# Second attention: output product to another bank, state product and key transposes later in a step, sums turned back behind the second energies

## The edit

The output product writes bank 1 and not bank 2, so that the next key product but one for that bank waits for the add into X. On TensorE the transposition of the keys goes behind the first gather, the state product to the end of the step, and the transposes of the sums behind the second energies. VectorE's mask of the state goes to the start of the next step, behind the add into X. ScalarE copies the second energies before the totals, and the keys by token after the heads. The two transposes of a step swap banks, and GpSimd's transfers 4 and 5 stand behind other events.

```diff
--- before.py
+++ after.py
@@ -807,8 +807,12 @@
                     pe.wait_ge(x_lo_here, i + 1)
                 if n >= 1:
                     pe.wait_ge(act_done, 2 * NTILES + NC1 * (n - 1) + c + 1)
+                elif c == 1:
+                    pe.wait_ge(x_new, NG)
                 elif c == 2:
-                    pe.wait_ge(x_new, NG)
+
+                    pe.wait_ge(kv1_ready, NG)
+                    pe.wait_ge(tot_here, NG)
                 product(bank[c], i, c * P).then_inc(up_done, 1)
 
             def down1(n):
@@ -871,6 +875,8 @@
                 pe.wait_ge(xT_ready, NG + columns_before(1, g + LEAD))
                 if g >= 1:
                     pe.wait_ge(u1_ready, g)
+                if g >= 3:
+                    pe.wait_ge(x_new, g - 2)
                 pe.matmul(bank[1], w_attn1[:, C:2 * C], flat(xTg(g)), start=True, stop=True).then_inc(k1_done, 1)
 
             def v_of(g):
@@ -942,9 +948,13 @@
                 m.then_inc(av_done, 1)
 
             def output1(y):
+
+                pe.wait_ge(u1_ready, min(y + 3, NG))
+                if y >= 1:
+                    pe.wait_ge(x_new, y)
                 pe.wait_ge(uo_ready, y + 1)
                 for i in range(GT):
-                    m = pe.matmul(bank[2][:, i * C:(i + 1) * C], uo1[y % 2][:, i * P:(i + 1) * P], wo1s, start=True, stop=True)
+                    m = pe.matmul(bank[1][:, i * C:(i + 1) * C], uo1[y % 2][:, i * P:(i + 1) * P], wo1s, start=True, stop=True)
                 m.then_inc(y1_done, 1)
 
             pe.wait_ge(out_ready, NTILES)
@@ -962,8 +972,6 @@
                 if has_sums(1, step):
 
                     pe.wait_ge(kv1_ready, min(g, NG))
-                    if y >= 1:
-                        pe.wait_ge(x_new, y)
                     if step in LOGITS[1]:
                         m = logits_by_columns(1, step, P)
                     if last:
@@ -980,43 +988,40 @@
                     tile_table(1, 3)
                 if new:
                     v_of(g)
+                if old:
+                    energies(e, 1)
                 if has_sums(1, step):
                     pe.wait_ge(sums_here, sums_upto(1, step))
                     if last:
                         sums_to_rows(2, 0, 1).then_inc(ss_done, 1)
                     if step in LOGITS[1]:
                         sums_to_rows(2, P, len(LOGITS[1][step])).then_inc(logits_done, len(LOGITS[1][step]))
-                if old:
-                    energies(e, 1)
                 if new:
                     u_of(g)
-
-                    if last:
-                        pe.wait_ge(tot_here, y + 1)
-                    elif g >= 1:
-                        pe.wait_ge(kv1_ready, g)
-                    if step in LOGITS[1]:
-                        pe.wait_ge(logits_here, NG + logits_before(1, step + 1))
-                    keys_by_token(g)
                 if old:
                     from_state(e)
                     gather(e, 0)
                 if new:
-                    state1(g)
+
+                    if last:
+                        pe.wait_ge(tot_here, y + 1)
+                    if step in LOGITS[1]:
+                        pe.wait_ge(logits_here, NG + logits_before(1, step + 1))
+                    if g >= 1:
+                        pe.wait_ge(kv1_ready, g)
+                    keys_by_token(g)
                 for k, n in enumerate(COLUMNS[1].get(step, ())):
 
-                    pe.wait_ge(u1_ready, g + 1)
+                    pe.wait_ge(v1_ready, g + 1)
                     if k == 1:
-                        pe.wait_ge(v1_ready, g + 1)
-                    transposes(1, n, 1 - k)
+                        pe.wait_ge(u1_ready, g + 1)
+                    transposes(1, n, k)
                 if last:
-
-                    if new:
-                        pe.wait_ge(kv1_ready, g + 1)
-                    pe.wait_ge(tot_here, y + 1)
                     output1(y)
                 if old:
                     gather(e, 1)
+                if new:
+                    state1(g)
 
 
             for n in range(NTILES + 1):
@@ -1456,7 +1461,7 @@
                 r = rms[:, y % 2, :, :]
                 dve.wait_ge(y1_done, y + 1)
                 for i in range(GT):
-                    m = dve.scalar_tensor_tensor(X[:, GT * y + i, :], bank[2][:, i * C:(i + 1) * C], r[:, 3, i:i + 1],
+                    m = dve.scalar_tensor_tensor(X[:, GT * y + i, :], bank[1][:, i * C:(i + 1) * C], r[:, 3, i:i + 1],
                                                  X[:, GT * y + i, :], ALU.mult, ALU.add)
                 m.then_inc(x_new, 1)
 
@@ -1467,6 +1472,8 @@
                 new, old, last = 0 <= g < NG, 0 <= e < NG, 0 <= y < NG
                 if 0 <= x < NG:
                     add_attention1(x)
+                if old:
+                    state1(e)
                 if new:
                     elu_plus_one(q1_exp, g, 0, e1[0], q1[g % 2], q1_max)
                 if old:
@@ -1769,22 +1774,22 @@
                 if new:
                     minus_exp(k1_done, g, 1, e1[1], k1_max, k1_exp)
                     tanh1(v1_done, g, 0, th1[0], v1_ready, v1_tanh)
+                if old and not masked_by_dve(e):
+                    copy_energies(e, 1)
                 if last:
                     totals(y)
                 if step in LOGITS[1]:
                     keep_logits(1, step)
-                if old and not masked_by_dve(e):
-                    copy_energies(e, 1)
                 if new:
                     queries1(g)
                     tanh1(u1_done, g, 1, th1[1], u1_ready, u1_tanh)
-                    keys_by_token(g)
                 for n in COLUMNS[1].get(step, ()):
                     normalise(1, n)
                 if new:
                     heads1(g)
+                    keys_by_token(g)
                 for k, n in enumerate(COLUMNS[1].get(step, ())):
-                    columns(1, n, 1 - k)
+                    columns(1, n, k)
                 s, names = ROUTE[1].get(step, NO_ROUTE)
                 if any("b" in n for n in names):
                     exponentials(1, s)
@@ -1883,10 +1888,10 @@
                     pool.wait_ge(v1_done, g + 1)
                 if i == 3 and 0 <= e < NG:
                     pool.wait_ge(en_done, 2 * e + 2)
-                if i == 4 and 0 <= e < NG:
+                if i == 4 and g < NG:
+                    pool.wait_ge(u1_done, g + 1)
+                if i == 5 and 0 <= e < NG:
                     pool.wait_ge(av_done, 2 * e + 1)
-                if i == 5 and g < NG:
-                    pool.wait_ge(state1_done, g + 1)
                 if i == 6 and 0 <= y < NG:
                     pool.wait_ge(y1_done, y + 1)
                 if i == 7 and 0 <= e < NG:
```

## The computation

```python
q = x @ Wq.T + bq; u = silu(x @ Wu.T + bu)
k = x @ Wk.T + bk; v = silu(x @ Wv.T + bv)
q, k, v = map(to_heads, (q, k, v))        # 8 heads of 16
q = elu(q); k = elu(k)
energy = einsum('bhnd,bhmd->bhnm', q, k) * tril(ones((n, n)))
out = einsum('bhnm,bhmd->bhnd', energy, v)
out = rms_norm(out, scale)
return (u * out) @ Wo.T + bo
```

## Where the time went without the edit

| | |
|---|---|
| median of 3 runs | 1091.86 us (1091.03 to 1095.23) |
| the profiled execution | 1094.72 us, span 1093.1 us |
| granted TensorE clock, mean | 0.925 |
| busy over the span | PE 83%, DVE 63%, POOL 57%, ACT 52% |
| from 520 to 768 us (second attention, 248 us) | PE 197.70 us, DVE 166.32, POOL 163.66, ACT 141.39, granted clock 0.91 |

### Profiler output for the unedited kernel

How to read it: one execution, slowest core, us unless ns; L and a number is a source line. 1 busy time by engine, 2 the same in 40 slices (tenths; PEclk the granted TensorE clock), 3 DMA queues, 4 the chain that set the end, 5 groups by cost and what they waited for, 6 DMA issues and landing times.

```text
span 1093.1 us, 22329 instructions
## 1 busy us (share of the span) xinstructions
PE 904.7 (83%) x7923; PEld 793.2 (73%) x7923; DVE 691.2 (63%) x1800; ACT 569.4 (52%) x1184; POOL 625.7 (57%) x605
## 2 busy tenths in 40 slices
PE   5789899897898878877878788857678899999893
PEld 4677778786888877764665556545568899999893
DVE  6867767853657777683477785775424555557664
ACT  4665454442555556436765666543235466556551
POOL 3166666664035674545666777655766566665563
PEclk9999899998999999896988999988679999999996
DMA  9699921122778876640111111105425776789994
GB/s 281 221 407 398 399 98 44 40 85 71 221 247 256 251 223 202 192 140 31 35 31 33 32 32 42 34 29 165 168 77 176 239 240 227 241 274 317 321 305 151
DMA packets 130510, 190.67 MB, mean 174 GB/s; under 512 B 15872, under 2 KB 85504, under 8 KB 130272
## 3 DMA queue, kind: packets, MB, share of 16 engines
q1 hardware_dynamic: 95520, 139.90, 38.1%
q0 software_dynamic: 16832, 34.77, 10.1%
q10 hardware_dynamic: 18048, 14.58, 4.4%
HBM read 110.47 MB, written 80.84 MB: 175 GB/s over the span
## 4 chain that ended last, share of the span: by engine, by line
PE 48%; DVE 15%; issue 12%; ACT 6%; SPq 6%; DMA 5%; POOL 4%; another core or an unknown queue 3%; DVEq 0%; ACTq 0%; POOLq 0%
PE pair L822 8%; DMA ex_stage<-in_experts 3%; PE pair L916 3%; PE pair L770 3%; PE pair L769 3%; PE pair L768 3%; PE pair L689 3%; POOL sent L1833 2%; PE pair L939 2%; DVE X L1373 2%; PE pair L761 2%; ACT a_rows L1531 2%; PE pair L609 2%; SPq L488 2%
## 5 line engine op out<-in xcount | busy, mean ns | idle before, releaser
L1833 POOL DMA_INDIRECT sent<-a_rows,slot x224 | 221.1, 987 | 134.7 <-issue 47.7
L1844 POOL DMA_INDIRECT ex_joined<-outs,slot x128 | 133.9, 1046 | 147.1 <-PE pair L761 91.8
L1930 POOL DMA_INDIRECT back<-ex_tile_out,address x142 | 156.1, 1099 | 103.1 <-DVE ex_tile_out L1365 66.0
L768 PE MATMUL pair<-ex_x_hi,ex_w_hi 128*128 128x256 f32 x497 | 153.0, 308 | 2.5 <-DVE ex_x_lo L1323 1.0
L769 PE MATMUL pair<-ex_x_lo,ex_w_hi 128*128 128x256 f32 x497 | 146.8, 295 | 4.7 <-issue 4.7
L770 PE MATMUL pair<-ex_x_hi,ex_w_lo 128*128 128x256 f32 x497 | 146.6, 295 | 0.9 <-issue 0.7
L1649 ACT ACTIVATE ex_w_hi<-ex_stage 128x768 fp32r<-128x768 f32 (+1 forms) x72 | 67.7, 940 | 150.5 <-DMA ex_stage<-in_experts 142.5
L822 PE MATMUL pair<-ex_stage,ex_hid 128*128 128x128 f32 x1136 | 137.6, 279 | 7.0 <-issue 6.9
L822 PEld LDWEIGHTS pair<-ex_stage,ex_hid 128*128 128x128 f32 x1136 | 133.9, 195 | 7.7 <-issue 7.7
L1317 DVE TENSOR_TENSOR ex_w_lo<-ex_stage,ex_w_hi 128x768 fp32r<-128x768 f32 (+1 forms) x72 | 77.5, 1077 | 93.2 <-ACT ex_w_hi L1649 56.8
L1674 ACT ACTIVATE ex_hid<-pair,ex_stage 128x256 f32<-128x256 f32 x284 | 108.4, 492 | 10.1 <-remote 7.6
(11 more groups left out here) (239 smaller groups left out, 2123.0 us busy)
## 6 DMA issues: line engine op xcount, KB each, us to landing
ex_stage<-in_experts SPq DMA_DIRECT2D x72, 578.0 KB
outs<-v_heads SPq DMA_DIRECT2D x8, 4352.0 KB
ex_stage<-in_experts SPq DMA_DIRECT2D x72, 320.0 KB
ex_tile_in<-sent SPq DMA_DIRECT2D x72, 128.0 KB
outs<-ex_tile_out SPq DMA_DIRECT2D x71, 128.0 KB
ex_joined<-back ACTq DMA_DIRECT2D x16, 512.0 KB
ex_tile_in<-sent SPq DMA_DIRECT2D x54, 132.0 KB
X<-in_x SPq DMA_DIRECT2D x16, 256.0 KB, 5.2
```

Source lines behind the costliest of these rows:

```text
L768: pe.matmul(o[:, of_half], wh, x_hi[i % 2][:, of_half], start=True, stop=False)
L1833: pool.indirect_dma_start(out=sent[layer], out_offset=bass.IndirectOffsetOnAxis(ap=slot_i[layer][k][:, s, j:j + 1], axis=0), in_=rows[laye ...
L1844: pool.indirect_dma_start(out=joined[g % NJOIN][:, j, k, :], out_offset=None, in_=outs, in_offset=bass.IndirectOffsetOnAxis(ap=slot_i[0][k ...
L1930: pool.indirect_dma_start(out=back, out_offset=bass.IndirectOffsetOnAxis(ap=address[i % NSIDE][:, s // HALF, s % HALF:s % HALF + 1], axis= ...
```

## Measured

Slower: a run takes 2.5% more time than it did.

The changed kernel took 1118.72 us in the median of 10 runs (1109.52 to 1126.03), against 1090.21 us (1088.26 to 1095.23) for the kernel before: a ratio of 1.0251, 95% interval 1.0216 to 1.0285. It is 2.5% slower. The profiled execution took 1110.57 us, 16 us more than that of before; it lies low among the runs, and 4.9 us of its time were won ahead of the second attention (the first q product starts at 484.85 us and not at 489.75), where the kernels are the same.

What follows compares the result with a forecast made beforehand. The prediction took TensorE's standing still in the second attention stage as what counts. It set 14.6 + 4 us gained against 14.5 us lost, some 4 us better: 1087.5 us, from 1078 to 1100.

Steps and rivals of the forecast that it cites:

- The waits of the output product for the mask of the state: Second attention, TensorE: output product's waits for the state's mask, 14.6 us over 12 steps, would go altogether.
- the strongest way to the other side: Key product and first energies begin 2.5 us later in 14 steps, against 1.7 won per step: 11 us slower, 1103 us.
- 9 x 0.5 + 5 x 2 = 14.5 lost: Key product waiting for the add into X: 0.5 us in nine steps, about 2 in five, 14.5 us lost.
- a stall of 1 us: Key product's wait for the add in the step shown: about 1 us, perhaps truly 0.5, as modelled TensorE ends run early.
- 2 us in five steps: Key product's wait for the add in the five steps where routing holds VectorE: about 2 us each.
- The stall of 9.4 us: TensorE's 9.4 us stall for X in the kernel before: it stays and only moves ahead.
- 4 us back: Slow matmuls follow TensorE waits of about 2 us; three or four fewer such stalls bring some 4 us back.

Runs made afterwards that it cites:

- the bank part alone: Kernel before with output product in bank 1, key product behind the add into X and transposes' banks swapped; keys, state product, mask and sums unmoved: 1125.65 us, ratio 1.0298.

## Review

### Why the prediction was wrong

The forecast was 1087.5 us, from 1078 to 1100, some 4 us faster (its terms, 4.1 us off 1091.86, give 1087.8). The kernel took 1118.72 us, 2.5% slower than the 1090.21 us of the kernel before beside it. The stretch compared below is twelve steps of the second attention, from the q product of group 3 to that of group 15: 202.8 us before, 229.9 us after. The experiments were measured beside runs of the kernel before with a median of 1095.8 to 1095.9 us, and their percentages are against those.

**The main cause** is the tie that the output product's new bank makes: the very next key product, that of the following step, uses bank 1 too, and must wait until VectorE has added the output product into X. It stalled for it in every step, 49.2 us in the twelve steps compared. Before, the sums waited for that add, in two of these steps, 11.0 us in all. With the bank part alone in the kernel before, the time was 1125.65 us, 3.0% slower; with the tie taken out of the changed kernel (the add reads the gated result in SBUF, so that the output projection is not in the result) it was 1092.14 us, 0.4% faster than before; with the tie kept and only the add moved one place earlier on VectorE it was 1088.98 us, 0.6% faster than before.

**What was right.** The waits of the output product for the mask of the state, 14.6 us, did go to nothing. The tie was named as the cost, and the strongest way to the other side was told rightly in kind (key product and first energies begin 2.5 us late in 14 steps, against 1.7 us won in each), but its 11 us and 1103 us were well under half of the loss that came: the key product stood still for 4.1 us a step on average.

**The step that failed** is the size of the tie: "9 x 0.5 + 5 x 2 = 14.5 lost". It measured 49.2 us in twelve steps.

- The forecast computed a stall of 1 us from one step of the kernel before, in which the add ended 2.9 us behind the second gather with 1.8 us of work in between, and then halved it, since the modelled ends of TensorE run early. The quietest steps stalled for 1.8 to 1.9 us, nearly four times the 0.5. In one of them the add ended 3.3 us behind the gather's modelled end (609.63 to 612.90) and the state and q products filled 1.5 us of it (to 611.13). The gather's end was early indeed, as VectorE's gating, which stood waiting for it, began at 611.18; but that delay already stood in the distance to the add. The q product, right ahead of the stall, ended where modelled, as ScalarE began to read it at 611.22. So the halving was the first error, and nothing in the rows supported it.
- It did not ask why the add ends where it does. The output product is ready a microsecond before the second gather ends, but in VectorE's program the add stands behind the gating, and the gating waits for that gather. In that quiet step VectorE stood still for 0.98 us, by the trace with the add's data there, and the gating and the add then took 1.72 us. With the add ahead of the gating the stalls fell from 49.2 to 14.1 us (15.8 with two small ones whose releaser the trace does not name), and the time from 1118.72 to 1088.98 us.
- It gave the routing on VectorE 2 us in five steps. Beside the one of 11.5 us, eight of the other eleven stalls were longer than 3 us, up to 4.98. In six of the eight VectorE had collecting or routing to do ahead of the gating or between gating and add. In the other two, of 3.04 and 3.28 us, it had been done with both; there the key product started 1.83 us behind ScalarE's first reading of the q product, as in the quiet steps (1.76 to 1.83), so these look like quiet stalls in which the q product ended later than modelled. No run settles that. With the last two pieces of routing in a step moved behind the add, the stalls fell to 31.1 us and the time to 1106.95 us, 1.0% slower than before.
- The stall of 9.4 us, the longest that the sums had had for the add, was to "only move ahead". It became 11.5 us, and with it the key product and first energies, which had run ahead of it, now ran behind it.

**The clock went the other way.** The forecast gave 4 us back, since stalls of about 2 us at the output product were followed by slow matmuls (three of the four were; behind the one of 2.08 us that ends at 622.93 the output, q and key products took 1.16, 1.13 and 1.02 us). The new stalls are longer. In the twelve steps the key pair took 1.98 to 2.05 us after each of the seven stalls above 3.3 us and 1.10 to 1.48 us after the five shorter ones, with a granted clock of 0.50 around one of the long ones, 1.2 GHz. The same matmuls of the twelve steps took 170.8 us and not 161.6: 9.2 us lost in place of 4 won, a third of the 27.1 us by which these steps are longer. With the output product in bank 7, where the first energies wait and the key product runs ahead of the stall, stalls of still 40.9 us went with a busy time of 158.7 us and a time of 1101.99 us, 0.8% slower than before.

**The gain was over-counted too.** Of the 14.6 us of waits that went, the new order without any tie keeps about 3 us (1092.14 against 1095.48 us for the kernel before without its tie, intervals overlapping): 28.2 us of waits came at the sums, for the same mask of the state, now made at the start of the next step, behind VectorE's routing. TensorE and VectorE pass work to each other several times in a step, and a wait that is taken out at one place leaves TensorE early for the next.

Not settled: how much of the 3 us is the later state and keys and how much the sums' place; no run here split them.

### What to carry to other kernels

When a result moves to another PSUM bank, its next user there inherits a wait for the engine that empties the bank; read from the trace when that engine's read ends, in its program's order and in the steps in which it has other work, and compare that with when the new user is ready, before pricing the move. If the reader stands in its program behind an operation that waits for something later, move the reader first: here one place took the kernel from 1.0251 to 0.9943 of the time before. The Trainium skill, "Perfetto Trace Analysis", section "Matmuls", says that independent groups of matmuls should rotate through different PSUM banks so that the emptying of one overlaps the next group's matmuls; here a change of bank alone didn't give that. In the changed kernel TensorE stood still while the add emptied bank 1 (611.78 to 612.90, key product at 613.05), since the key product, its second group of the step, wanted that bank. With the add one place earlier the trace shows the overlap: the add ran from 553.09 to 554.22 beside the state and q products, and the key product started at 554.43. In the kernel before it was there too, as the bank being emptied was next wanted only behind the first energies.

### What the runs showed of the hardware

The length of a stall was not the only measure of its price; what stood right behind it counted as well. In the changed kernel, with stalls of 49.2 us ahead of the key product, key pairs took 20.4 us and energies 37.0 us in the twelve steps; with the output product in bank 7 and stalls of 40.9 us one pair later, they took 12.3 and 34.9 us. Single stalls of the same length did differ: in the changed kernel a stall of 3.31 us was followed by a key pair of 1.98 us, and one of 3.28 us by a pair of 1.10.

```profile
592.30 0.69 ACT L1717 ACTIVATE a_e<-pair,bqk1neg 128x512 f32<-128x512 f32 x1 [2.12 <-PE pair L871]
...
595.50 1.98 PE L880 MATMUL pair<-xT,w_attn 128*128 128x512 f32 x2 [3.31 <-DVE X L1464]
...
722.15 0.69 ACT L1717 ACTIVATE a_e<-pair,bqk1neg 128x512 f32<-128x512 f32 x1 [4.22 <-PE pair L871]
...
723.98 1.10 PE L880 MATMUL pair<-xT,w_attn 128*128 128x512 f32 x2 [3.28 <-DVE X L1464]
```

The two stalls are of one length only by the modelled end of the q product (592.19 and 720.70). ScalarE, which stood waiting for it both times, began to read it 0.11 us behind that end in the first and 1.45 us in the second, so that the key product started 3.20 and 1.83 us behind the reading. Counted in this way, six of the changed kernel's 13 gaps are 1.76 to 1.83 us and were followed by key pairs of 1.10 to 1.48 us; the other seven are 3.20 us and longer and were followed by pairs of 1.98 to 2.05. It is no rule: with routing moved behind the add a gap of 1.84 us was followed by a pair of 1.83 us, and another of 1.83 us by one of 1.10. A modelled end can be checked against the first reader that stood waiting for it.
